# Wide keys held once in f32 instead of as two f32r parts, with unit projections moved into the narrow attention loops

### What is the reference?

```python
# layer 0: narrow attention, 16 heads of 16; self, then cross to the encoder rows, then an MLP
x = x + attention(layernorm(x), self, mask) @ w_ao + b_ao
x = x + attention(layernorm(x), enc, cross_mask) @ w_co + b_co
x = x + gelu(layernorm(x) @ w1 + b1) @ w2 + b2
# layer 1: twice a wide cross attention (16 heads of 128) to the same encoder rows, then an MLP
def cross(q_in, kv_in, wq, bq, wk, bk, wv, bv, wo, bo, bias_k, bias_v):
    q, k, v = heads(q_in @ wq + bq), heads(kv_in @ wk + bk), heads(kv_in @ wv + bv)
    k, v = append(k, bias_k), append(v, bias_v)            # a 257th key and value
    w = softmax(q @ k.T / sqrt(128))
    return merge(w @ v) @ wo + bo
x = x + cross(ln1(x), enc, ...1)
x = x + cross(ln2(x), enc, ...2)
x = x + gelu_exact(ln(x) @ w_fc1 + b_fc1) @ w_fc2 + b_fc2
```

### What was edited?

- A wide key is stored once, as plain f32. ScalarE's eviction writes it; DVE's second eviction (the low part) is gone. The 257th key of all units is written by one copy at the start instead of one small DVE copy for each unit.
- The query is kept in f32 as well: one DVE eviction instead of one on ScalarE followed by one on DVE.
- Wide scores are one f32 matmul of 257 columns instead of three f32r matmuls of 258.
- keys and vals have a place for each of the 16 units.
- DVE splits both halves of the weights (key half, value half), at the even projections and for the unit two ahead. ScalarE no longer splits.
- FILLS: self loop 6 projections (was 1), cross loop 7 (was 1), "last" loop 5 (was 16). All other places keep their numbers.
- The order of loads changes: q and o of layer 1 come one by one between the units' loads.

```diff
-SLOTS = 10
-SP = S + 2
+SP = S + 1
...
-        ("self", [0] * 16 + [0, 0, 0, 1, 0], {"raw": 1, "norm": 1, "turn": 1, "st": 0, "ln": 1, "q": 1, "q2": 1}),
-        ("cross", [0] * 16 + [0, 0, 0, 1, 0], {"raw": 1, "norm": 1, "turn": 1, "st": 0, "ln": 1, "l2": 1, "q": 2}),
+        ("self", [0] * 11 + [1, 0, 1, 0, 1, 0, 1, 1, 1, 0], {"raw": 1, "norm": 1, "turn": 1, "st": 0, "ln": 1, "q": 1, "q2": 1}),
+        ("cross", [0] * 9 + [1, 0, 1, 0, 1, 0, 1, 0, 1, 1, 1, 0], {"raw": 1, "norm": 1, "turn": 1, "st": 0, "ln": 1, "l2": 1, "q": 2}),
         ("mlp", [], {"gelu": 1, "st": 2, "ln": 1, "l2": 1, "q": 1, "q1": 1}),
         ("wide", [1] * 20 + [0], {"out": 1, "st": 1, "ln": 1, "l2": 1, "q": 1, "q1": 1}),
-        ("last", [2] + [1] * 14 + [0] * 6, {})):
+        ("last", [1] * 5 + [0] * 16, {})):
...
-        bias_key = sb("bias_key", [P, PH * H1, 2], f32r)
-        keys = sb("keys", [P, SLOTS, 2, 2, SP], f32r)
-        vals = sb("vals", [P, SLOTS, KT, 2 * HD1])
+        keys = sb("keys", [P, UNITS, 2, SP])
+        vals = sb("vals", [P, UNITS, KT, 2 * HD1])
...
-        qh, ql = sb("qh", [P, 3, P], f32r), sb("ql", [P, 3, P], f32r)
+        qT = sb("qT", [P, 3, P])
...
# SyncE, the order of loads
-            for u in range(3, 6):
+            for u in range(3, 8):
                 load_vb(u)
                 load_kv(u + 1)
             sp.wait_ge(x_new, 2)
             for v in range(3):
                 load_q(v)
             load_o(0)
-            for u in range(6, 8):
-                load_vb(u)
-                load_kv(u + 1)
+            load_vb(8)
+            load_kv(9)
             for v in range(3, PAIRS):
                 load_q(v)
                 load_o(v - 2)
+            load_vb(9)
+            load_kv(10)
...
+            for u in range(10, UNITS):
                 load_vb(u)
                 if u + 1 < UNITS:
                     load_kv(u + 1)
-                if u < PAIRS + PAIRS // 2 + 2:
-                    load_o(u + 2)
+                load_q(u - 2)
+                load_o(u - 2)
...
# GpSimd
-                    if a == 0 and s == H0 + 2:
+                    if a == 0 and s == 8:
                         split_lo(1, 0)
-                    if a == 0 and s == 11:
+                    if a == 0 and s == 10:
+                        value_bias(0)
+                    if a == 0 and s == H0 + 1:
                         add_bias(0)
-                    if a == 0 and s == 13:
-                        value_bias(0)
...
# ScalarE, fill
-                if p % 4 == 1 and u + 1 < UNITS:
-                    split_hi(u + 1)
                 if p % 2:
                     return
                 act.wait_ge(f_mm, p + 1)
-                if u >= SLOTS:
-                    act.wait_ge(s_mm, 2 * (u - SLOTS) + 2)
-                act.activation(keys[:, u % SLOTS, r, 0, 0:S], fill_bank(p)[:, 0:S], ACT.Identity,
-                               bias=col("bk", 2 * u + r), scale=1.0).then_inc(f_hi, 1)
+                act.activation(keys[:, u, r, 0:S], fill_bank(p)[:, 0:S], ACT.Identity,
+                               bias=col("bk", 2 * u + r), scale=1.0).then_inc(f_key, 1)
...
# DVE, split and fill
-                dve.tensor_copy(kv_h[:, u % RING_W, 0:2 * D], raw_kv[:, u % RING_KV, 0:2 * D]).then_inc(kv_hi, 1)
+                dve.tensor_copy(kv_h[:, u % RING_W, at], raw_kv[:, u % RING_KV, at]).then_inc(kv_hi, 1)
...
-                if p % 4 == 0:
-                    if u >= SLOTS:
-                        dve.wait_ge(s_mm, 2 * (u - SLOTS) + 2)
-                    dve.tensor_copy(keys[:, slot, :, :, S:SP], bias_key[:, 2 * u:2 * u + 2, :].unsqueeze(3).to_broadcast(
-                        [P, 2, 2, SP - S])).then_inc(kb, 1)
                 if p % 2 == 0:
-                    dve.wait_ge(f_hi, 2 * u + r + 1)
-                    dve.scalar_tensor_tensor(out=keys[:, slot, r, 1, 0:S], in0=fill_bank(p)[:, 0:S],
-                                             scalar=col("bk", 2 * u + r), in1=keys[:, slot, r, 0, 0:S], op0=ALU.add,
-                                             op1=ALU.subtract).then_inc(f_ev, 1)
+                    if u + 2 < UNITS:
+                        split_hi(u + 2, r)
                 else:
                     dve.wait_ge(vb_diff, u + 1)
                     dve.wait_ge(f_mm, p + 1)
-                    if u >= SLOTS:
-                        dve.wait_ge(pv_mm, 2 * (u - SLOTS) + 2)
-                    dve.tensor_tensor(vals[:, slot, r, :], fill_bank(p)[:, 0:S], v_bias[:, u % 2, :],
-                                      ALU.add).then_inc(f_ev, 1)
-                    if r == 1 and u + 2 < UNITS:
-                        split_hi(u + 2)
+                    dve.tensor_tensor(vals[:, u, r, :], fill_bank(p)[:, 0:S], v_bias[:, u % 2, :],
+                                      ALU.add).then_inc(f_val, 1)
...
# the query's eviction, DVE
-            def query_lo(gl):
-                dve.wait_ge(q_hi, gl + 1)
-                dve.scalar_tensor_tensor(out=ql[:, gl % 3, :], in0=query_bank(gl),
-                                         scalar=col("bq", gl), in1=qh[:, gl % 3, :], op0=ALU.add,
-                                         op1=ALU.subtract).then_inc(q_lo, 1)
+            def query_out(gl):
+                dve.wait_ge(q_mm, gl + 1)
+                if gl >= 3:
+                    dve.wait_ge(s_mm, gl - 2)
+                dve.tensor_scalar(qT[:, gl % 3, :], query_bank(gl), col("bq", gl), None, ALU.add).then_inc(q_ev, 1)
...
# PE, scores
-                mm3(bank[gl % 2][:, 0:SP], qh[:, gl % 3, :], ql[:, gl % 3, :], keys[:, u % SLOTS, hh, 0, :],
-                    keys[:, u % SLOTS, hh, 1, :], True, True).then_inc(s_mm, 1)
+                pe.matmul(bank[gl % 2][:, 0:SP], qT[:, gl % 3, :], keys[:, u, hh, :], start=True,
+                          stop=True).then_inc(s_mm, 1)
```

More of the change, by code:

```diff
@@ L167, in build @@
         m_up, m_gelu, m_down = sem("m_up"), sem("m_gelu"), sem("m_down")
[L169 to L173, removed]
+        q_scaled, kv_hi, kv_lo, vb_diff, kb, f_mm, f_key, f_val = (sem(n) for n in (
+            "q_scaled", "kv_hi", "kv_lo", "vb_diff", "kb", "f_mm", "f_key", "f_val"))
+        q_mm, q_ev, s_mm, s_max, s_exp, s_rs, s_pn = (sem(n) for n in (
+            "q_mm", "q_ev", "s_mm", "s_max", "s_exp", "s_rs", "s_pn"))
         t_mm, t_ev, pv_mm, c_ev, o_mm = (sem(n) for n in ("t_mm", "t_ev", "pv_mm", "c_ev", "o_mm"))
@@ L297, in _ @@
                     load_kv(u + 1)
-                if u < PAIRS + PAIRS // 2 + 2:
-                    load_o(u + 2)
+                load_q(u - 2)
+                load_o(u - 2)
+            for v in range(UNITS - 2, UNITS):
+                load_q(v)
+                load_o(v)
             sp.wait_ge(m_down, 1)
@@ L331, in split_lo @@
                 at = slice(c * 2 * D, (c + 1) * 2 * D)
-                pool.wait_ge((kv_hi, vv_hi)[c], u + 1)
+                pool.wait_ge(kv_hi, 2 * u + c + 1)
                 pool.tensor_tensor(kv_l[:, u % RING_W, at], raw_kv[:, u % RING_KV, at], kv_h[:, u % RING_W, at],
@@ L338, in value_bias @@
                 if u >= 2:
-                    pool.wait_ge(f_ev, 4 * (u - 2) + 4)
+                    pool.wait_ge(f_val, 2 * (u - 2) + 2)
                 pool.tensor_tensor(v_bias[:, u % 2, :], raw_vb[:, u % 2, 0, :], raw_vb[:, u % 2, 1, :], ALU.subtract).then_inc(vb_diff, 1)
@@ L528, in _ @@
                         encoder()
-                    if a == 0 and s == 2:
-                        split_hi(0)
                     if s == PV0[3]:
@@ L556, in _ @@
             run(fill, filled, ("mlp", "gelu"), ("mlp", "st"), ("mlp", "ln"), ("mlp", "l2"))
[L558 to L563, removed]
             def wide_turned(gl):
@@ L589, in _ @@
                 before = ("mlp", "wide")[ph]
[L590 to L593, removed]
+                run(fill, filled, (before, "q"), (before, "q1"))
                 for n in range(H1 + TAIL1):
@@ L600, in _ @@
                         wide_exps(gl)
-                    if n + 2 < H1:
-                        query_hi(gl + 2)
                     if LAG1 + 1 <= n < H1 + LAG1 + 1:
@@ L641, in normalise, with split_hi @@
                                       ALU.subtract, ALU.mult).then_inc(ln_xn, 1)
-            def split_hi(u):
+            def split_hi(u, c):
+                at = slice(c * 2 * D, (c + 1) * 2 * D)
                 dve.wait_ge(d_kv[u % RING_KV], 16 * (u // RING_KV + 1))
@@ L646, in split_hi @@
                     dve.wait_ge(f_mm, 4 * (u - RING_W) + 4)
-                dve.tensor_copy(kv_h[:, u % RING_W, 0:2 * D], raw_kv[:, u % RING_KV, 0:2 * D]).then_inc(kv_hi, 1)
+                dve.tensor_copy(kv_h[:, u % RING_W, at], raw_kv[:, u % RING_KV, at]).then_inc(kv_hi, 1)
             def fill(p):
                 u, r = p // 4, p % 4 // 2
-                slot = u % SLOTS
-                if p % 4 == 0:
-                    if u >= SLOTS:
-                        dve.wait_ge(s_mm, 2 * (u - SLOTS) + 2)
```

(44 more changed lines are left out.)

### What does the profiler show before the change?

How to read it: one execution, slowest core, us unless ns; L and a number is a source line. 1 busy time by engine, 2 the same in 40 slices (tenths; PEclk the granted TensorE clock), 3 DMA queues, 4 the chain that set the end, 5 groups by cost and what they waited for, 6 DMA issues and landing times.

```text
span 200.5 us, 4315 instructions; the slowest of 8 cores (198.6 to 200.5 us)
## 1 busy us (share of the span) xinstructions
PE 179.2 (89%) x1348; PEld 159.5 (80%) x1348; DVE 119.3 (59%) x366; ACT 115.8 (58%) x360; POOL 78.3 (39%) x107
## 2 busy tenths in 40 slices
PE   8599789969897679999999999997969999999794
PEld 7587456857566579879899999997869999998693
DVE  1429794568864472497855665748688565552400
ACT  2136998334987627356766675743638665566440
POOL 4157553179500293194520440557716060000200
PEclk9799999999999999999999999999999999999999
DMA  4999829953000039929999999997820473000000
GB/s 101 248 187 306 284 66 172 365 197 119 39 3 3 0 37 237 251 26 172 293 269 240 286 335 199 259 150 271 214 77 3 140 185 100 0 0 3 0 0 26
DMA packets 16037, 29.40 MB, mean 147 GB/s; under 512 B 1424, under 2 KB 7184, under 8 KB 16016
## 3 DMA queue, kind: packets, MB, share of 16 engines
q1 hardware_dynamic: 16016, 29.13, 54.7%
HBM read 29.00 MB, written 0.13 MB: 145 GB/s over the span
## 4 chain that ended last, share of the span: by engine, by line
PE 67%; DVE 14%; issue 7%; ACT 6%; POOL 2%; DMA 2%; POOLq 0%; DVEq 0%; ACTq 0%
PE bank L821 8%; PE bank L1070 7%; PE bank L1082 7%; PE bank L823 7%; PE bank L822 7%; PE bank L1035 6%; PE bank L908 5%; PE bank L1057 4%; PE bank L1010 4%; PE bank L1018 3%; PE bank L915 2%; DVE xn L640 2%; ACT p L491 2%; DVE keys L657 2%; PE bank L932 2%
## 5 line engine op out<-in xcount | busy, mean ns | idle before, releaser
L333 POOL TENSOR_TENSOR kv_l<-raw_kv,kv_h 128x512 fp32r<-128x512 f32 x32 | 41.4, 1294 | 51.9 <-DVE kv_h L647 45.0
L441 ACT ACTIVATE keys<-bank,vec 128x256 fp32r<-128x256 f32 x32 | 15.2, 474 | 24.3 <-PE bank L823 24.2
L821 PE MATMUL bank<-encTh,kv_h 128*128 128x256 f32 x64 | 22.1, 346 | 4.0 <-DVE keys L661 3.9
L758 DVE TENSOR_REDUCE nm<-bank 128x1 f32<-128x257 f32 x32 | 13.6, 424 | 20.1 <-PE bank L823 20.0
L821 PE MATMUL bank<-kv_h,encTh 128*128 128x256 f32 x64 | 21.7, 339 | 2.2 <-DVE vals L669 1.6
L569 ACT ACTIVATE pt<-bank 128x256 f32<-128x256 f32 x32 | 12.3, 385 | 16.5 <-PE bank L1057 15.3
L491 ACT ACTIVATE p<-um,umin 128x256 f32<-128x256 f32 x32 | 16.5, 517 | 8.0 <-DVE umin L708 7.6
L908 PE MATMUL bank<-k,q_rows 128*128 128x256 f32 x64 | 19.5, 394 | 1.3 <-DVE tm L700 0.9
L661 DVE SCALAR_TENSOR_TENSOR keys<-bank,vec,keys 128x256 fp32r<-128x256 f32 x32 | 15.2, 474 | 8.3 <-ACT keys L441 8.2
L1070 PE MATMUL bank<-pt,vals 128*128 128x128 f32 x128 | 19.6, 275 | 0.2 <-ACT c L582 0.2
L1035 PE MATMUL bank<-hT,raw_q 128*128 128x128 f32 x128 | 19.5, 275 | 0.0
(11 more groups left out here) (99 smaller groups left out, 466.2 us busy)
## 6 DMA issues: line engine op xcount, KB each, us to landing
raw_kv<-in_kv SPq DMA_DIRECT2D x16, 512.0 KB, 8.1
raw_vb<-in_vb SPq DMA_DIRECT2D x16, 256.0 KB, 7.7
raw_q<-in_q SPq DMA_DIRECT2D x16, 256.0 KB, 9.9
raw_o<-in_o SPq DMA_DIRECT2D x16, 256.0 KB, 9.6
w_up<-in_w SPq DMA_DIRECT2D x1, 1024.0 KB, 11.0
w_down<-in_w SPq DMA_DIRECT2D x1, 1024.0 KB, 14.2
w_up<-in_wf SPq DMA_DIRECT2D x4, 256.0 KB, 3.4
w_down<-in_wf SPq DMA_DIRECT2D x4, 256.0 KB, 4.1
```

The lines of the kernel that those rows point to most:

```text
L333: pool.tensor_tensor(kv_l[:, u % RING_W, at], raw_kv[:, u % RING_KV, at], kv_h[:, u % RING_W, at], ALU.subtract).then_inc(kv_lo, 1)
L441: act.activation(keys[:, u % SLOTS, r, 0, 0:S], fill_bank(p)[:, 0:S], ACT.Identity, bias=col("bk", 2 * u + r), scale=1.0).then_inc(f_hi, 1)
L821: pe.matmul(dst, lh, rh, start=start, stop=False)
```

### How long did it take before?

| | |
|---|---|
| time, median of 3 runs | 202.98 us (202.53 to 204.25) |
| profiled execution: span of the slowest core | 200.5 us (its own device time is not recorded) |
| spans of the eight cores | 198.6 to 200.5 us |
| PE busy | 179.2 us (89%) |
| DVE, ScalarE (ACT), GpSimd (POOL) busy | 119.3, 115.8, 78.3 us |
| granted TensorE clock, mean of a core | 0.991 to 1.000 |
| chain that ended last | PE 67%, DVE 14%, issue 7%, ACT 6% |

### What happened to the run time?

Slower: a run takes 2.1% more time than it did.

| | before | changed |
|---|---|---|
| time, median of 4 runs | 202.93 us | 206.97 us (206.21 to 209.11) |
| ratio to before | 1 | 1.0206 (1.0146 to 1.0266) |
| spans of the eight cores in the profile | 198.6 to 200.5 us | 197.7 to 204.4 us |

The kernel became 4.0 us slower, where a gain to 198.9 us was forecast. In some executions the cores of one die or of both run at a lower clock throughout; all times and ratios here are of executions without this, and where an experiment had only one or two of these, each is given.

What follows compares the result with a forecast made beforehand. TensorE was taken to bound the wide loops, with the narrow loops less full. From 203.0 us, 5.6 off for the wide loops, 3.5 off for boundaries and 5 added for the narrow loops gave 198.9 us, range 194.5 to 203.2.

Steps and rivals of the forecast that it cites:

- the way to slower: DVE splits weights two units ahead; where not landed, everything stops; two 3 us stops give 208 us; slower: chance 0.11.
- The charge for the narrow loops: Self and cross loops: 11 projections bring 7.9 us of TensorE work, partly absorbed, and weight splits; 5 us charged.
- 7.9 us: Second wide loop: 11 projections removed, each six matmuls of 0.12 us, 0.72 us each, 7.9 us saved.
- idle time of up to 2 us per loop: Narrow loops: idle time of second halves and tails absorbs some added TensorE work, about 2 us per loop at most.
- The price of the f32 scores: Both wide loops: one f32 matmul takes 0.43 us against 0.36, 0.07 more, 2.3 us over 32 heads.
- The shorter boundaries: Between stages: the 257th-key copy, key's low part and one query eviction leave the chain; 3.5 us gained over all boundaries.

### Why was the prediction wrong?

The four combinations of where DVE splits the weights and where the projections are done, all with keys and queries in f32. "Early" is the change's place of the splits, "late" the same splits three projections later; the order of loads goes with the place of the projections, the new one with the moved ones.

| ratio to the kernel before | early splits | late splits |
|---|---|---|
| projections in their old places | 1.0289 (209.5 us) | 0.9855 (200.7 us) |
| 11 projections moved into the narrow loops | 1.0206 (207.0 us, the change) | 0.9887 (201.6 us) |

Median length of the stages in us; in brackets the shortest of the eight cores:

| | self | cross | MLP | wide 1 | wide 2 |
|---|---|---|---|---|---|
| before | 36.84 (36.19) | 30.80 | 14.17 | 52.16 | 51.40 |
| the change | 41.77 (40.42) | 33.36 | 14.38 | 54.10 | 41.74 |
| late splits, moved | 40.93 (40.41) | 34.04 | 14.25 | 52.52 | 41.84 |
| late splits, old places | 38.77 (37.34) | 29.18 | 13.74 | 52.56 | 50.08 |
| early splits, old places | 38.42 (37.04) | 30.06 | 13.74 | 56.29 | 50.60 |

**The main cause is one that the prediction named as the way to slower and left out of its sum: DVE stops in its queue for weights that have not landed.** The change lets DVE split the weights of the unit two ahead at the even projections of a unit, where the key half used to be split after its last. DVE takes its instructions in order. On core 3 of the changed kernel it stood 4.59 us before a split whose weights were still on their way, with the query's eviction and a row maximum ready behind it; TensorE then waited 2.97 us. Each core stopped two to four times, 2.4 to 7.0 us in all, and no core of the kernel before stopped once. With the same splits three projections later, and nothing else changed, the kernel takes 201.6 us in place of 207.0, ratio 0.9887 to the kernel before in place of 1.0206: the outcome changes sign. With the projections in their old places the same step is larger, 209.5 to 200.7 us. A run that left most of the columns of these weights unloaded, with the splits left early, points the same way: 202.5 and 204.2 us. Of the 8.1 us between the forecast of 198.9 us and the measured 207.0 the early splits are thus 5.4. The prediction priced this way at 208 us (two stops of 3 us, and 8 us in the narrow loops), close to the 207 measured, and gave slower a chance of 0.11. The diff had the evidence for a larger one: the weights of unit 12 stand behind an output load that waits for the second head's output product of the first wide loop, and DVE wants them soon after. On core 3 that output load was issued at 112.98 us and the weights at 113.92, and DVE, after a stop of 2.17 us, split them at 119.47.

**A stop can cost more than its length, since TensorE's clock may fall after it.** With early splits and the projections in their old places, the first wide loop takes 53.4 us on a core that hardly stopped, 55.46 us after a stop of 2.7 us with the clock at 1.00, and 57.19 us after one of 2.4 us on a core whose granted clock then went to 0.65 and 0.50 for 4 us (half is 1.2 GHz of 2.4). TensorE had stood idle for 1.9 us on the first of these two and for 2.0 us on the second. The stop alone thus cost about 2.1 us, and stop and fall together 3.8 us. The Trainium skill (TensorE: Matmul & The Clock Gate, "What's actually happening") has the clock at 1.2 GHz when the engine has been idle and at 2.4 GHz after it has been busy; the trace agrees on the two levels, 0.50 and 1.00, and also has the core that kept 1.00 after idling 1.9 us. The same happened ahead of the cross loop of the changed kernel: on the three cores where DVE stopped there for 1.0 to 2.0 us the clock then went to 0.50 and the cross stage took 35.1 to 35.8 us, against 33.2 to 33.4 on the other five. The prediction had no term for the fall of the clock. Nor had it one for the spread: the cores stop at different lengths, since their loads land at different times, and the slowest of eight sets the time. The first wide loop took 52.13 to 52.17 us before and 53.58 to 58.40 us in the changed kernel.

**The charge for the narrow loops was too low: 5 us forecast, 7.2 to 8.4 us measured.** With late splits on both sides, moving the 11 projections (and their loads) costs 3.1 us in the self stage (shortest cores, 40.41 against 37.34), 4.9 in the cross stage and 0.5 in the MLP stage, 8.4 us in all. It gives back 8.2 us in the second wide loop (50.08 to 41.84), where 7.9 us was forecast. So moving them is worth nothing with late splits: the shortest cores of both kernels end within 0.2 us of each other, and the intervals of the two ratios overlap. With early splits on both sides the shortest cores give 3.4 + 3.2 + 0.6 = 7.2 us for the same three stages, since the place of the splits matters to the cross stage too: late ones make it 0.8 us longer with the moved projections (34.04 against 33.2 on the shortest cores) and 0.9 us shorter with the old places (29.18 against 30.06). The prediction took idle time of up to 2 us per loop as room, from TensorE's 19.87 busy of 22 us in the cross loop. But a projection also brings its splits, evictions and bias work along: in 22 us from the start of the cross loop on core 6 GpSimd worked 9.11 us before (44 to 66 us) and 13.47 us after the change (52 to 74 us), and TensorE 19.57 and 20.40 us. With two thirds of these projections' matmuls taken away, 6.2 us of TensorE work, the narrow stages gave back only 3.5 us, so TensorE holds them for about half of the time. What holds them for the rest, DVE, ScalarE or GpSimd, was not separated.

**What was right, and what was right in direction only.** The price of the f32 scores was right: 0.44 us from their start to the next matmul (94.42 and 94.86 us on core 3), against 0.36 before, where 0.43 was forecast. The shorter boundaries were forecast at 3.5 us, against 2.3 us for the scores, a gain of 1.2 us together. Measured by the kernel with f32 keys, late splits and old places, the two together, with the work of the splits moved to DVE, gain 3.0 us (ratio 0.9855, 2.2 to 3.7 us by its interval), so this term was too small. In the stages: cross 1.6 us shorter, MLP 0.4, second wide loop 1.3, the first wide loop 0.4 longer, and the self stage 1.2 longer on the shortest core, where DVE now does four splits and did two. That adds up to 1.8 us; where the rest of the 3.0 lies is not shown. The second wide loop was forecast to become 6.7 us shorter (7.9 less 1.2 for its scores) before boundaries, and became 9.7 us shorter.

**The sum again, on the core that ended last in each profile** (from 197.92 to 201.84 us, 3.9 us): self +5.75, cross +4.61, MLP +0.68, first wide loop +2.55, second -9.67. Forecast was -4.1. Some of this is chance of the run: a core whose clock is at 0.50 around 8 to 10 us is 1 to 2 us longer in the self stage, and one core of the kernel before had that too. On the core that ended last in the changed kernel the clock fell four times, at 7, 34, 48 and 82 us, and only the fall at 48 us followed a stop for weights.

### What carries over to other kernels?

When a diff moves an instruction earlier in an in-order queue, look up what it waits for and when that is issued, at each of its places. Place a split or copy whose load may not have landed as late as its reader allows, since everything behind it stops with it. Work moved out of a full loop is free only if the loop that takes it has room on every engine that the work uses: add up all of its parts there, and take the wanted gap from distances between starts, not from busy shares. And judge each part of a bundled change alone: here one part was worth 3 us, one next to nothing, and one lost 5 to 9 us and hid the first.

### What did the runs show of the hardware?

- The clock also fell without a stop for a load. With late splits and moved projections, core 3 at the start of the MLP had TensorE busy for 0.97 us of 2, and then a clock of 0.72 and 0.50; its MLP stage took 15.10 us, and 14.24 on cores that kept 1.00. The columns are the stretch, the busy us of TensorE, its weight loads, DVE, ScalarE and GpSimd, the granted clock, and DMA's share and GB/s:

```profile
78.00:80.00 2.00, 0.97 (x6) 0.77 (x6) 1.56 (x4) 0.07 (x1) 1.77 (x3) 1.00 0.79 174
80.00:82.00 2.00, 1.45 (x8) 1.43 (x8) 1.46 (x4) 0.46 (x1) 2.00 (x3) 0.72 1.03 310
82.00:84.00 2.00, 1.90 (x9) 1.62 (x8) 0.61 (x1) 0.48 (x1) 2.00 (x3) 0.50 0.82 158
```

  The kernel before had a stretch as thin on the same core and kept 1.00. What decides between the two is not shown.

```profile
66.00:68.00 2.00, 0.96 (x5) 0.51 (x4) 0.86 (x3) 1.83 (x3) 0.00 (x0) 1.00 0.00 0
```

- DVE's split took 0.42 us alone and 1.50 us beside GpSimd's split of the other part (slowest core of the changed kernel, timeline of DVE and GpSimd):

```profile
28.28 1.46 POOL L327 TENSOR_TENSOR kv_l<-raw_kv,kv_h 128x512 fp32r<-128x512 f32 x1
...
28.53 1.50 DVE L616 CAST kv_h<-raw_kv 128x512 fp32r<-128x512 f32 x1
```

  It ends 0.29 us after GpSimd's (28.53 + 1.50 against 28.28 + 1.46). The Trainium skill (SBUF — State Buffer, "Who interferes with whom") says that a cast on DVE can take the pair of ports that DVE shares with GpSimd, and that whichever of the two issues first has the pair for its whole instruction; the trace agrees, with GpSimd first and 1.50 us for a cast that takes 0.42 alone.
- Loads in a deep queue are slow to land: the same 512 KB took 3.2 us at the least and 12.7 us at the most on the slowest core of the changed kernel; the longest stood right behind the 2 MB of the MLP's weights.
